# Extra TensorE matmuls around the first mix and the band's first scores, and the band lead's mask moved to TensorE

### What is the reference?

```python
x = x + attn_a(_layernorm(x), Wq, Wk, Wv, Wo)      # 16 heads of 16, causal, with -slope * distance added to the scores
x = x + ffn(_layernorm(x), W_r, W_k, W_v, mu_r, mu_k)
x = x + attn_b(_layernorm(x), Wq, bq, Wk, bk, Wv, bv)  # 16 heads, keys at most 64 positions away
x = x + ffn(_layernorm(x), W_r, W_k, W_v, mu_r, mu_k)

# ffn: x_prev is x one token earlier
r = sigmoid((mu_r * x + (1 - mu_r) * x_prev) @ W_r)
k = (mu_k * x + (1 - mu_k) * x_prev) @ W_k
out = r * (square(relu(k)) @ W_v)
```

### What does the change do?

A helper `keep_busy` writes `n` products of `ident` with itself (float32, 128 x 128) into a PSUM bank that nothing reads at that time. It is called with 12 at the end of full attention, with 3, 5, 3 and 8 at four places in the first chunks of the first mix (only where `wo_sb` is given, so not in the last mix), and with 20 ahead of the band's first scores. In the band's lead TensorE adds the mask into each piece's bank (a product with `identb` ahead of each of the two products), and VectorE takes one plain maximum over the two tiles of a piece, or one a tile in the last pair. `mask_q` becomes bf16 in SBUF and in the constants. The pieces of the other groups are still masked by VectorE. A small unused tile shifts what is allocated behind it.

```diff
--- before.py
+++ after.py
@@ -582,6 +582,12 @@
             place += len(uses)
             out.append(uses) if kind == "piece" else out[-1].extend(uses)
     return out
+
+
+def keep_busy(pe, bank, ident, n):
+
+    for _ in range(n):
+        pe.matmul(bank[0:P, 0:P], ident[:], ident[:], start=True, stop=True)
 
 
 def split_rows(dve, bank, rows, cols, n, place, max_parts, max_rest, ring_ready, ring_read, max_loaded, split_step):
@@ -995,6 +1001,7 @@
                     values(at - 1)
                 for use in uses[cuts[1] if at < len(UNITS) else 0:]:
                     use_ring(use)
+            keep_busy(pe, pS_banks[0], ident, 12)
 
         @block.scalar
         def _(act):
@@ -1275,12 +1282,14 @@
             projection.wait_psum_read(pe)
             pe.wait_ge(pads_set, 1)
 
-            def piece_into(bank, g, h, t):
+            def piece_into(bank, g, h, t, masked=False):
                 for a in range(2):
                     rows, cols = q_rows(t + a), k_cols(t + a)
-                    mm = pe.matmul(bank[0:rows, 2 * P * a:2 * P * a + cols],
-                                   q_op[0:NPROD, g * HG + h, (t + a) * P:(t + a) * P + rows],
-                                   k_op[0:NPROD, g * HG + h, (t + a) * P:(t + a) * P + cols], start=True, stop=True)
+                    part = bank[0:rows, 2 * P * a:2 * P * a + cols]
+                    if masked:
+                        pe.matmul(part, identb[:, 0:rows], mask_q[:, band_edge(t), a, 0:cols], start=True, stop=False)
+                    mm = pe.matmul(part, q_op[0:NPROD, g * HG + h, (t + a) * P:(t + a) * P + rows],
+                                   k_op[0:NPROD, g * HG + h, (t + a) * P:(t + a) * P + cols], start=not masked, stop=True)
                 mm.then_inc(ring_ready, 1)
 
             def flip_maxima(bank, n):
@@ -1344,7 +1353,7 @@
                 if at == first_late:
                     projection.wait_direct(pe, ITEMS_OF_HALF[0][-2:])
                 wait_past(pe, ring_read, at - LEAD_BANKS + 1)
-                piece_into(lead_bank(at), 0, *p)
+                piece_into(lead_bank(at), 0, *p, masked=True)
             wait_past(pe, ring_read, lead - LEAD_BANKS)
             flip_maxima(lead_bank(lead - 1), 0)
 
@@ -1355,6 +1364,7 @@
 
                     for use in uses:
                         use_ring(use)
+                    keep_busy(pe, pO, ident, 20)
                     uses, early = [], []
                 if g < G:
                     if j == 0:
@@ -1416,8 +1426,17 @@
             feed_forward.vector(dve, statistics_first, False)
             projection.vector(dve)
             dve.wait_ge(pads_set, 1)
-            for at, p in enumerate(lead_pieces):
-                piece(lead_bank(at), at, 0, *p)
+            for at, (h, t) in enumerate(lead_pieces):
+                bank = lead_bank(at)
+                dve.wait_ge(ring_ready, at + 1)
+                if t + 1 < BT - 1:
+                    op = dve.reduce_max(maxes[:, 0, h, t:t + 2], bank.rearrange("p (a c) -> p a c", a=2), AX.X)
+                else:
+                    for a in range(2):
+                        rows, cols = q_rows(t + a), k_cols(t + a)
+                        op = dve.reduce_max(maxes[0:rows, 0, h, t + a:t + a + 1],
+                                            bank[0:rows, 2 * P * a:2 * P * a + cols], AX.X)
+                op.then_inc(ring_read, 1)
             finish_maxima(0, lead - 1)
             split_maxima(lead_bank(lead - 1), 0, lead - 1)
             read = lead
@@ -1755,14 +1774,21 @@
                                       ident[0:QW, 0:QW])
                 mm.then_inc(xT_ready, 1)
 
+        unused = pR.rearrange("p n a c -> p (n a c)")
         for c in range(2):
             turn_heads(c)
+            if wo_sb is not None:
+                keep_busy(pe, unused, ident, 3)
             project_heads(c)
+            if wo_sb is not None and c == 0:
+                keep_busy(pe, unused, ident, 5)
         transpose(0)
         for c in range(NC):
             cols = size(chunks[c])
             if c + 2 < NC:
                 turn_heads(c + 2)
+            if wo_sb is not None and c == 0:
+                keep_busy(pe, unused, ident, 8)
             pe.wait_ge(blend_done, 2 * c + 1)
             if pK is pV:
                 wait_past(pe, prod_done, pairs_before(c))
@@ -1827,8 +1853,9 @@
         mu = sb("mu", [P, 2, CH])
         qk_bias = sb("qk_bias", [P, 2, CH])
         v_bias = sb("v_bias", [P, C])
-        mask_q = sb("mask_q", [P, 3, 2, 2 * P])
+        mask_q = sb("mask_q", [P, 3, 2, 2 * P], BF16)
         mask_k = sb("mask_k", [P, 3, 2 * P], BF16)
+        sb("beyond_parts_first", [P, 64])
 
         def project_all(*memory):
             return project(*memory, "proj_a", ident, x, None, [ins[f"L0_attn_a_W{n}"] for n in "qkv"], False,
@@ -1944,7 +1971,7 @@
         "ident": eye, "identb": eye.astype(bf16),
         "mask_q": masked(p[None, :] <= p[:, None]), "mask_k": masked(p[None, :] >= p[:, None]),
         "q_fixed": q_fixed, "k_fixed": k_fixed,
-        "band_q": np.stack([np.stack([band_q(t), band_q(t + 1)], 1) for t in (0, 2, BT - 2)], 1).astype(np.float32),
+        "band_q": np.stack([np.stack([band_q(t), band_q(t + 1)], 1) for t in (0, 2, BT - 2)], 1),
         "band_k": np.stack([band_k(j) for j in (0, 1, BT - 1)], 1),
     }
```

### What did one profiled run look like?

How to read it: one execution, slowest core, us unless ns; L and a number is a source line. 1 busy time by engine, 2 the same in 40 slices (tenths; PEclk the granted TensorE clock), 3 DMA queues, 4 the chain that set the end, 5 groups by cost and what they waited for, 6 DMA issues and landing times. The chain is left out here.

```text
span 634.2 us, 12003 instructions; the slowest of 8 cores (628.7 to 634.2 us)
## 1 busy us (share of the span) xinstructions
PE 556.5 (88%) x4507; PEld 345.5 (54%) x4507; DVE 440.9 (70%) x1308; ACT 299.4 (47%) x543; POOL 186.0 (29%) x282
## 2 busy tenths in 40 slices
PE   2699769999999999999999999788996398999696
PEld 1477424455555555555565654465654166666474
DVE  4667789999998788787566660265377889972751
ACT  1344314656556666666676567132252033435252
POOL 2576411112041411312211577223375000000233
PEclk9799959999999999999999999598999589999899
DMA  6469969506039565000000000000036520000002
GB/s 149 118 121 162 77 68 55 134 4 132 1 81 203 117 141 127 2 2 2 2 2 2 3 3 2 1 0 0 8 78 167 154 56 4 3 2 5 1 16 61
DMA packets 42826, 35.92 MB, mean 57 GB/s; under 512 B 15260, under 2 KB 40672, under 8 KB 42768
## 3 DMA queue, kind: packets, MB, share of 16 engines
q1 hardware_dynamic: 39367, 33.30, 28.4%
q10 hardware_dynamic: 1865, 1.67, 1.0%
q0 software_dynamic: 1536, 0.17, 0.2%
HBM read 19.13 MB, written 5.43 MB: 39 GB/s over the span
## 5 line engine op out<-in xcount | busy, mean ns | idle before, releaser
L1034 DVE TENSOR_REDUCE full_maxes<-full_pM 116x1 f32<-116x444 f32 (+12 forms) x421 | 221.5, 568 | 53.3 <-PE full_pM L908 29.8
L1023 ACT ACTIVATE full_probs<-full_pS 116x696 f32<-116x696 f32 (+4 forms) x320 | 185.1, 628 | 120.0 <-PE full_pS L951 98.6
L905 PE MATMUL full_pM<-full_k_local,full_q_local 117*116 117x401 bf16 (+10 forms) x352 | 118.3, 347 | 2.2 <-DVE full_maxes L1034 1.4
L967 PE MATMUL full_pO<-full_probs,v_far 116*32 116x348 f32 (+4 forms) x1280 | 107.5, 407 | 0.1
L951 PE MATMUL full_pS<-full_q_local,full_k_local 120*116 120x348 bf16 (+4 forms) x512 | 104.7, 282 | 2.8 <-ACT full_probs L1023 2.2
L905 PEld LDWEIGHTS full_pM<-full_k_local,full_q_local 117*116 117x116 bf16 x352 | 43.8, 129 | 63.3 <-DVE full_maxes L1034 53.6
L951 PEld LDWEIGHTS full_pS<-full_q_local,full_k_local 120*116 120x116 bf16 (+1 forms) x512 | 58.5, 131 | 21.2 <-ACT full_probs L1023 10.8
L1386 ACT ACTIVATE band_probs<-band_pS 128x1024 f32<-128x1024 f32 (+2 forms) x40 | 37.6, 941 | 47.0 <-PE band_pS L1322 46.7
L1397 DVE CUSTOM_DVE_ANT_0 band_pM<-band_pM,mask_q 128x256 f32<-128x256 f32 (+1 forms) x138 | 52.6, 440 | 9.5 <-issue 8.7
L967 PEld LDWEIGHTS full_pO<-full_probs,v_far 116*32 116x32 f32 (+1 forms) x1280 | 25.3, 108 | 31.9 <-issue 26.0
L1321 PE MATMUL band_pS<-mask_k,identb 128*128 128x256 bf16 (+2 forms) x160 | 36.7, 273 | 5.3 <-DMA band_q_op<-band_max_parts 5.3
(11 more groups left out here) (215 smaller groups left out, 893.5 us busy)
## 6 DMA issues: line engine op xcount, KB each, us to landing
full_k_local<-k_parts SPq DMA_DIRECT2D x24, 200.5 KB
full_q_local<-q_parts SPq DMA_DIRECT2D x48, 72.5 KB
band_k_op<-band_parts_apart SPq DMA_DIRECT2D x18, 116.0 KB, 2.3
band_q_op<-proj_b_parts SPq DMA_DIRECT2D x12, 116.0 KB, 2.6
band_q_op<-band_parts_apart SPq DMA_DIRECT2D x12, 116.0 KB, 2.3
k_extra<-proj_a_parts SPq DMA_DIRECT2D x12, 111.0 KB, 8.5
full_k_local<-const_k_fixed SPq DMA_DIRECT2D x4, 300.8 KB
x_mid<-in_L_attn_a_x SPq DMA_DIRECT2D x1, 1160.0 KB
```

What stands on the lines that cost most here:

```text
L905: mm = pe.matmul(bank[0:QW, 0:p.width], queries(s, h, p.tile * QW, QW, rows), keys(h, p.key, p.width, rows), start=True, stop=not p.diagonal)
L967: mm = pe.matmul(pO[VW * h:VW * (h + 1), unit.lo:unit.width], v_sb[0:rows, unit.tile, g * HG + h], probs[0:rows, u % 2, h, unit.lo:unit.wi ...
L1023: act.activation(probs[0:rows, u % 2, 2 * pair:2 * pair + 2, unit.lo:unit.width], pS[0:rows, pair, :, unit.lo:unit.width], ACT.Exp).then_i ...
L1034: dve.reduce_max(maxes[:, p.turn, row, p.part:p.part + 1], bank[0:QW, 0:p.width], AX.X).then_inc(ring_read, 1)
```

### How long did it take before?

| | before |
|---|---|
| median of 3 runs | 633.73 us (631.41 to 642.42) |
| the profiled execution's own time | 635.99 us |
| its span on the slowest core | 634.2 us (cores 628.7 to 634.2) |
| PE busy | 556.5 us, 88% |
| DVE busy | 440.9 us, 70% |
| ACT busy | 299.4 us, 47% |
| POOL busy | 186.0 us, 29% |

### What was predicted before the run?

Where the change acts, one engine at a time was taken to set the end. The terms 4.6 + 1 + 0.9 + 2.6 + 1.5 made 10.6 us; less about a tenth, 633.7 - 9.7 = 624.0 us, range 618.5 to 631.0.

### Did it help?

The kernel now needs 0.72% less time.

| | before | after |
|---|---|---|
| median | 633.73 us (9 runs) | 628.41 us (9 runs, the lowest 626.72) |
| ratio to before, 95% interval | | 0.9928 [0.9903, 0.9953] |
| the profiled execution's own time | 635.99 us | 628.91 us |
| its span on the slowest core | 634.2 us | 627.1 us (cores 621.8 to 627.1) |
| PE busy | 556.5 us, 88% | 565.5 us, 90% |

A forecast was written before the change was run, and what follows sets the result against it.

The forecast's parts named there:

- The 20 fills take about 2.1 us, inside the wait for the stored maxima.: Ahead of the band's first scores: 20 added products last about 2.1 us and fit in an existing wait.
- The price of 0.1 us: Each added float32 product on TensorE was taken to last some 0.1 us at full clock.
- The prediction's way to a slower kernel: Clock falls anyway, TensorE sets the lead at 0.76 us or more a piece, first scores 1.5 us later: some 637 us.
- The first scores at full clock: In the band behind the lead: the flip of the maxima and the first scores at full clock give 1.5 us.
- The opening: First mix's start: held clock cuts projections to 1.8 and 3.5 us, 4.6 less, and transposes between them give about 1.
- the key product that follows: First mix, next key product, which also ran below full clock: perhaps 0.9 us less.
- The lead: Band's lead: one plain maximum replaces two masked passes, about 0.60 us a piece, 0.16 less, 2.6 us over 16 pieces.
- Being busier it should stay there: Band's lead: TensorE, with four matmuls a piece, should stay at full clock, 0.38 us a piece against 0.76 at half.
- less a tenth: About a tenth taken off the summed 10.6 us, for later waits that absorb some, leaving 9.7 us.

### Why was the prediction wrong in size?

A fill is one of the extra float32 products of `keep_busy`. "On the median core" gives the median of the eight cores of one execution.

**Main cause of the measured 5.3 us.** Fills that keep TensorE's clock up in the first mix's opening bring most of the gain: with the fills at the end of full attention and in the first mix alone, the kernel took 630.4 us against 636.2, ratio 0.9916, by which it is 5.3 us less. The lead with TensorE's mask alone brings 3.1 us (ratio 0.9951). Together that would be 8.4, and the changed kernel without the 20 fills ahead of the band's first scores has 8.1 (ratio 0.9873, with an interval of 5.5 to 10.6 us). With the 20 fills 5.3 are left: they are the main cause of what is missing. Eight in their place make the median core's span 3.0 us shorter than twenty (620.4 us against 623.4 on one chip), and by the traces none in their place would leave it about 2 us shorter.

**The step that failed: "The 20 fills take about 2.1 us, inside the wait for the stored maxima."** They took 5.45 us on the slowest core and 6.6 to 7.0 us on the seven others, and the wait was 3.2 to 3.4 us. So the first scores came 2.9 us later on the median core. The price of 0.1 us was that of one row of the profile, and a float32 matmul is two such rows: 20 calls are 40 rows. The rows of the kernel before already showed it, as the projection of two tiles has 4 calls in the source (2 tiles, 2 halves) and "x8" in the chain of waits. By them (0.216 us for 256 columns, half of it for 128), 20 calls at full clock are 40 rows of 0.108 us, 4.3 us, or 1.1 more than the wait, and at half clock some 8 us. The second error is the clock at which they run: TensorE is idle while VectorE ends the lead (0.59 us busy in 4 us), the clock falls on every core, and the fills begin at half clock, 0.21 us a row. The prediction's way to a slower kernel had fills of over 4 us that delay the scores by 1.5 us, tied to a clock that falls all the same. The Trainium skill, page "FP8 and Floating Point Precision", section "TensorE Precision Notes", says that true FP32 makes four passes through the array. The Trainium skill, page "TensorE: Matmul & The Clock Gate", section "Wait — 56ns, not 53.3ns?", puts the time from one matmul of 128 columns to the next at 55.6 ns at 2.4 GHz; an estimate from these two pages is 0.22 us a fill. The trace agrees: the 24 rows at the end of full attention start from 393.9 to 396.5 us, 0.113 apart and 0.226 us a fill, at the granted clock of 1.00, which is 2.4 GHz.

**The first scores at full clock, forecast at 1.5 us of gain together with the transposition of the maxima ahead of them.** The gain is there in its own stage (5.7 us down to 3.1 from the first score to the third exponential), but the first score had come 2.9 us later. Behind this stage VectorE's pieces set the pace, and the stretch to the next negated maxima is 0.6 us longer. From the lead's negated maxima to the next ones it is 24.0 us instead of 23.2, where the prediction had it 1.5 shorter. With 8 fills, which even at half clock end about where the wait ends (3.6 us; the first score comes 6.2 us after the maxima, as with none), it is 21.5 us, 1.7 shorter than before: the forecast gain was there for fills that fit. The transposition itself still ran next to a fall of the clock. Behind the next negated maxima another 0.6 us is lost on the median core with 20 fills and nothing with 8 or with none; this loss the prediction did not have.

**The opening, forecast at 5.6 us, with 0.9 for the key product that follows.** The mechanism held on every core: the clock stayed at 1.00 through the opening, which takes 9.4 us everywhere. The size was read on one core, the slowest, where the clock had been at half for 13.7 us; there the opening took 14.6 us and the gain is 5.2. On the others it had been at half for 3.4 to 6.8 us, the opening took 10.6 to 11.5, and the gain is 2.0 on the median core. The rest of the mix was worth more than the 0.9: it takes 42.5 us on the median core before, 41.6 in the changed kernel where the clock falls at the second key product, and 39.9 where it holds. That clock fell on two of eight cores instead of seven; on the core of the profile it did, and the product took 5.05 us as before. The whole mix gains 4.6 us on the median core (53.9 to 49.3), of 6.5 forecast. The two misses, 3.6 us too much for the opening and 1.7 too little for the rest, cancel in part, by luck.

**The lead, forecast at 2.6 us.** A plain maximum came out at 0.604 us a piece, as forecast (0.60). The stage fell by 3.0 us (15.5 to 12.5) where the clock holds, and by 2.1 on the median core of the changed kernel. "Being busier it should stay there" was thus true only in part: the clock fell for 3.4 us as the lead began on five of eight cores, and four matmuls at half clock, 0.85 us a piece, held the first pieces up for 1 us.

**The sum on the median core.** Forecast were 6.5 for the mix, 2.6 for the lead and 1.5 for the first scores, 10.6, less a tenth. Measured were 4.6 and 2.1, then 0.8 lost at the first scores and 0.6 behind them, together 5.3. The largest miss is that of the first scores, 2.3 us.

**What was no part of it.** The bf16 mask and the spacing tile alone gave a ratio of 1.0024, with an interval that holds 1. The 3.1 us that the profile of the changed kernel is ahead of the other before the first mix are by this not the change's. They seem to be the chip's: on one chip the mix began at 398.8 to 399.7 us (median of the cores) in four different kernels, with or without the new placement, and on another at 395.7 and 396.4 in two; on that other chip the kernel before was 2.4 us faster too (633.6 against 635.9), though no trace of it was taken there.

**What stays open.** Why the clock falls once more in the band of the kernel with 20 fills was not settled: near 566 us on two of the eight cores in its first trace, where it adds up to 3 us and one of which is the slowest, and between 509 and 518 us on two cores of that trace and three of its second, where it adds 1.2 us. With 8 fills no core shows it. The lead with TensorE's mask alone shows a similar fall near 570 us on one core, and the opening's fills alone one near 525 us on another, so the 20 fills are not its only condition.

### What carries over to other kernels?

Price a filler by its rows in the profile, not by its calls, at both clock levels, and put in no more than the wait ahead of the next real instruction holds; here 8 of 20 just fitted at half clock, and the other 12 made the median core 3 us longer. A fill paid here where TensorE sits on a serial chain just behind an idle stretch. Ahead of the scores the higher clock was worth less: 8 fills made the first score to the third exponential 1.6 us shorter than none did, and 0.6 of it was lost in the next stage, which VectorE sets. Read a clock loss on all cores before it is summed: in the opening the slowest core gained 5.2 us, the median core 2.0.

### What did the runs show of the hardware?

- The granted clock differed between the cores of one execution at the same place of the code: in the opening of the first mix it was at half for 3.4 us on some, 6.8 and 13.7 on others, and from the lead to the first scores of the kernel before for 20 us on some and 27 on others. The 24 openings without fills fall in two groups, 10.6 to 11.5 and 14.4 to 14.8 us, with none between.
- A float32 matmul of 128 columns was issued as two rows, 0.113 us apart at full clock (24 from 393.9 to 396.5 us) and 0.21 at half (16 from 492.9 to 496.1 us).
- Two chips differed in the opening of full attention, where the DMA engines are nearly full (88% of their time from 60 to 100 us on one core of the kernel before): the first exponential came at 91.7 to 91.9 us (median of the cores) in all four variants on one chip and at 89.1 and 89.4 in two on another, and the kernel before took 635.9 and 633.6 us on them.
